# Three chained attentions on eight cores: first weights with the norm columns, and another order in the last group

### Which function is being tuned?

```python
# x: (128, 64, 128), ctx: (128, 64, 96), mask: (128, 64)
x = cross_attention(ln1(x), ln1(x), wq1, wk1, wv1, wo1, bo1) + x      # 16 heads of 64
x = cross_attention(ln2(x), ctx, wq2, wk2, wv2, wo2, bo2) + x         # 16 heads of 64
x = geglu_ffn(ln3(x), w_geglu, b_geglu, w_ffout, b_ffout) + x         # h * gelu(gate), 512 wide
...
score = einsum('bhqd,bhkd->bhqk', Q, K) / sqrt(128)                   # 8 heads of 128, keys from ctx
attn = softmax(where(mask, score, -inf))
out = einsum('bhqk,bhkd->bqhd', attn, V).reshape(B, -1, H * D) @ Wo + x
return (out - mean(out)) * rsqrt(var(out) + EPS) * gamma + beta
```

### Which lines change?

The six norm columns and the bias columns of the FFN are stored ahead of the query and key weights, so that they arrive with the first quarter, and their own transfers are gone. ScalarE splits the second quarter after it has rounded the first rows (it did so before). Six filler products of the identity follow the transposes of the first rows. The low parts of the value weights are taken by GpSimd in step -1, slot 3, not by VectorE in slot 1. At the end, the residuals of the group before last are added in slot 1 of the last step, ahead of the scaling of the group before it; for the last two groups TensorE adds the residual rows (a product with the identity), ScalarE copies the odd heads out, and VectorE adds the even ones in two passes. Centring moves to right behind the statistics, all four groups have output rows and statistics of their own, and turns and values of the last step alternate.

```diff
+FIRST_FILL = 6
+def joined(v):
+    return LAST_STEP - 1 <= v <= LAST_STEP
 def norm_slots(m):
...
-    return (ready, 3), (ready + 1, 0 if m < END_NORM else 1)
+    if m < END_NORM:
+        return (ready, 3), (ready + 1, 0)
+    return ((ready, 3), (ready + 1, 1)) if ready < LAST_STEP else ((ready, 1), (ready + 1, 3))
...
+    if (v, s) == (LAST_STEP, 2):
+        return [("value", u, 0), *turns(u - 1), ("value", u, 1), *turns(u)]
...
             for n in range(QK_SPLITS):
-                at = slice(4 * n, 4 * n + 4)
-                sp.dma_start(raw_self[:, at, :], t["wqk1"].rearrange("p (k n) -> p k n", k=16)[:, at, :]).then_inc(self_loaded[n], 16)
-                if n == 0:
-                    sp.dma_start(norm_cols[:, :], t["norm_cols"]).then_inc(cols_loaded, 16)
+                at = slice(COLS + 4 * n * P if n else 0, COLS + (4 * n + 4) * P)
+                sp.dma_start(first[:, at], t["wqk1"][:, at]).then_inc(self_loaded[n], 16)
...
+                if joined(v):
+                    for e in range(2):
+                        part = slice(64 * e, 64 * e + 64)
+                        pe.matmul(last_bank(u)[0:64, e * HALF + p * D:e * HALF + (p + 1) * D], ident[part, part],
+                                  x[part, group(v) * TPG + p, :], start=True, stop=False)
...
                         head(("head", v + 2))
+                        if v + 2 == SELF.first:
+                            for _ in range(FIRST_FILL):
+                                pe.matmul(ps_o[:, 0:P], ident[:, :], ident[:, :], start=True, stop=True)
...
+            def odd_heads(v, tiles):
+                g, n, at = group(v), len(tiles), tiles[0] * D
+                act.wait_ge(pv_done, pv_total(2 * v + tiles[-1]))
+                for e in range(2):
+                    copy(flat(orow[64 * e:64 * e + 64, g, tiles[0]:tiles[0] + n, :]),
+                         last_bank(2 * v + tiles[-1] if n < TPG else 2 * v)[64:128, e * HALF + at:e * HALF + at + n * D]).then_inc(odd_copied, 1)
...
             split_self(0)
-            split_self(1)
...
+                    if (v, s) == (LAST_STEP, 1):
+                        odd_heads(v - 1, range(TPG))
+                    if (v, s) == (LAST_STEP + 1, 2):
+                        for m in TAIL_NORMS:
+                            odd_heads(v - 1, norm_tiles(m))
                     if (v, s) == (-2, 3):
+                        split_self(1)
                         split_self(2)
                         split_self(3)
-                    if (v, s) == (-1, 1):
+                    if (v, s) == (-1, 3):
                         split_self(4)
                         split_self(5)
...
+                if joined(v):
+                    for e in range(2):
+                        dst = flat(orow[64 * e:64 * e + 64, g, tiles[0]:tiles[0] + n, :])
+                        dve.wait_ge(odd_copied, odd_total(g, tiles) + e + 1)
+                        ins = dve.tensor_tensor(dst, bank[0:64, e * HALF + at:e * HALF + at + n * D], dst, ALU.add)
+                    ins.then_inc(resid_done, 1)
+                    return
...
+                        if (v, s) == (LAST_STEP, 1):
+                            last_residual(v - 1, range(TPG))
...
                     if rows_for is not None and rows_for >= END_NORM:
-                        centre(rows_for)
                         scale_out(rows_for)
+                    if stats_of is not None and stats_of >= END_NORM:
+                        centre(stats_of)
+                    if (v, s) == (LAST_STEP + 1, 3):
+                        for m in TAIL_NORMS:
+                            centre(m)
+                            scale_out(m)
...
-                    if (v, s) == (-1, 1):
-                        split_self(4)
-                        split_self(5)
...
+                    if (v, s) == (-1, 3):
+                        split_values(0)
+                        split_values(1)
```

More of the change, by code:

```diff
@@ L92 @@
 FFN_NORM, END_NORM = 2 * NG, 3 * NG
+LAST_STEP = LAST.first + NG - 1
+def joined(v):
+    return LAST_STEP - 1 <= v <= LAST_STEP
 def norm_slots(m):
@@ L98, in norm_slots @@
     ready = m - FFN_NORM + CROSS.first + 1 if m < END_NORM else m - END_NORM + LAST.first + 1
-    return (ready, 3), (ready + 1, 0 if m < END_NORM else 1)
+    if m < END_NORM:
+        return (ready, 3), (ready + 1, 0)
+    return ((ready, 3), (ready + 1, 1)) if ready < LAST_STEP else ((ready, 1), (ready + 1, 3))
 NORMS = range(END_NORM + NG - 1)
 TAIL_NORMS = range(END_NORM + NG - 1, END_NORM + NG + 1)
-LAST_STEP = LAST.first + NG - 1
 FFN_NORMS = range(FFN_NORM, END_NORM)
@@ L118, in norm_tiles, with stat_set @@
     return range(m - TAIL_NORMS[0], m - TAIL_NORMS[0] + 1) if m in TAIL_NORMS else range(TPG)
+def stat_set(m):
+    return 0 if m < END_NORM else 1 + norm_group(m)
 def stats_total(m):
@@ L204 @@
 SELF_SPLITS, QK_SPLITS = 6, 4
+COLS, BIAS_COL = 16, 8
 SPLITS = {(0, 3): ("ctx", 0), (1, 0): ("ctx", 1), (1, 1): ("q", 0), (1, 2): ("k", 0), (1, 3): ("q", 1), (2, 0): ("k", 1),
@@ L272, in build @@
         stats = sb("stats", [P, TPG, 6])
-        moments = sb("moments", [P, TPG, 2])
-        rstd = sb("rstd", [P, TPG])
-        varp = sb("varp", [P, TPG])
+        moments = sb("moments", [P, 1 + NG, TPG, 2])
+        rstd = sb("rstd", [P, 1 + NG, TPG])
+        varp = sb("varp", [P, 1 + NG, TPG])
         eps = sb("eps", [P, TPG])
@@ L286, in build @@
         gate_t = sb("gate_t", [P, FC, TOK])
-        orow = sb("orow", [P, 2, TPG, D])
+        orow = sb("orow", [P, NG, TPG, D])
         w_split = {a.name: hi_lo(f"w_{a.name}", [P, 24, P]) for a in (SELF, CROSS)}
@@ L295, in build @@
         wf_t = sb("wf_t", [P, FC, P])
-        norm_cols = sb("norm_cols", [P, len(NORM_COLS)])
         vecs = sb("vecs", [P, len(VECS), D])
-        cols = sb("cols", [P, 2 * FC])
-        raw_a, raw_b = sb("raw_a", [P, 24 * P]), sb("raw_b", [P, 24 * P])
+        first = sb("raw_a", [P, COLS + 24 * P])
+        raw_a, raw_b = first[:, COLS:COLS + 24 * P], sb("raw_b", [P, 24 * P])
+        norm_cols, cols = first[:, 0:len(NORM_COLS)], first[:, BIAS_COL:BIAS_COL + 2 * FC]
         def views(buf, *parts):
@@ L326, in build @@
         x_first, x_second, x_rest = sem("x_first"), sem("x_second"), sem("x_rest")
-        cols_loaded, vecs_loaded, mask_loaded, ctx_loaded = sem("cols_loaded"), sem("vecs_loaded"), sem("mask_loaded"), sem("ctx_loaded")
+        vecs_loaded, mask_loaded, ctx_loaded = sem("vecs_loaded"), sem("mask_loaded"), sem("ctx_loaded")
         scaled = sem("scaled")
@@ L331, in build @@
         last_loaded, ffn_loaded = sem("last_loaded"), sem("ffn_loaded")
-        out_sent = [sem("out_sent0"), sem("out_sent1")]
+        out_sent = sem("out_sent")
         ident_ready, const_ready, mask_step = sem("ident_ready"), sem("const_ready"), sem("mask_step")
         ones_ready = sem("ones_ready")
-        self_high, self_low = sem("self_high"), sem("self_low")
+        self_high, self_low, values_low = sem("self_high"), sem("self_low"), sem("values_low")
         split_high, split_low = sem("split_high"), sem("split_low")
@@ L341, in build @@
         pv_done, ot_copied = sem("pv_done"), sem("ot_copied")
-        half_added, resid_done = sem("half_added"), sem("resid_done")
+        half_added, odd_copied, resid_done = sem("half_added"), sem("odd_copied"), sem("resid_done")
         stat, var_ready, scaled_ready, rstd_ready = sem("stat"), sem("var_ready"), sem("scaled_ready"), sem("rstd_ready")
@@ L369, in last_bank, with odd_total @@
             return ps_s if u == UNITS - 1 else ps_o
+        def odd_total(g, tiles):
+            return 2 * (g + 1 - (NG - 1) + tiles[0])
         def tokens(v, batch, n):
@@ L444, in _ @@
             sp.dma_start(mask_i, t["mask"].rearrange("(a b) s -> a (b s)", a=1)).then_inc(mask_loaded, 16)
-            sp.dma_start(cols[:, :], t["b_geglu"]).then_inc(ffn_loaded, 16)
             sp.dma_start(wf_t[:, :, :], t["w_ffout"].rearrange("p (k n) -> p k n", k=FC)).then_inc(ffn_loaded, 16)
             sp.wait_ge(scores_done, scores_total(4))
-            sp.wait_ge(self_low, SELF_SPLITS)
+            sp.wait_ge(self_low, QK_SPLITS)
+            sp.wait_ge(values_low, SELF_SPLITS - QK_SPLITS)
             for dst, name in ((wq_last, "wq3"), (wk_last, "wk3"), (wv_last, "wv3")):
@@ L459, in _ @@
                 sp.wait_ge(rows_ready, m + 1)
[L460 to L463, removed]
+                sp.dma_start(orows[:, g * TPG + tiles[0]:g * TPG + tiles[-1] + 1, :], orow[:, g, tiles[0]:tiles[-1] + 1, :])\
+                    .then_inc(out_sent, 16)
+            sp.wait_ge(out_sent, 16 * (NG + 1))
         @block.tensor
@@ L509, in down @@
                 if f == 0:
-                    pe.wait_ge(ffn_loaded, 32)
+                    pe.wait_ge(ffn_loaded, 16)
                 ring_read(pe, [("up", f, 0), ("up", f, 1)])
@@ L587, in values @@
                 a = attn(v)
-                if u == 2 * SELF.first and h == 0:
-                    pe.wait_ge(self_low, SELF_SPLITS)
```

(60 more changed lines are left out.)

### What does the profiler show before the change?

One profiled execution on the slowest core, in us unless ns is written; L12 is line 12 of the kernel. 1 busy time (PEld: TensorE's weight loads), 2 busy tenths in 40 slices (PEclk: granted clock), 3 DMA queues, 4 the chain that ended last, 5 costly groups with the idle time before them and its releaser, 6 DMA issues.

```text
span 243.9 us, 8794 instructions; the slowest of 8 cores (242.8 to 244.3 us)
## 1 busy us (share of the span) xinstructions
PE 225.1 (92%) x3844; PEld 208.1 (85%) x3844; DVE 168.9 (69%) x351; ACT 143.9 (59%) x238; POOL 78.8 (32%) x88
## 2 busy tenths in 40 slices
PE   6298999999999999999999999999999999999930
PEld 6197889999999999999999899799999989988730
DVE  2478976986956848566686556657672766788985
ACT  2444697768758758466684596359257448354610
POOL 2010756365454351430512402160431212132412
PEclk9679999999999999999999999999999999999996
DMA  5913607006004000000000000000000000000010
GB/s 102 329 54 116 169 7 173 3 4 215 5 12 163 7 3 0 3 3 3 4 3 4 3 3 0 3 3 3 3 0 3 4 0 3 3 3 22 4 40 25
DMA packets 6056, 9.16 MB, mean 38 GB/s; under 512 B 1761, under 2 KB 3809, under 8 KB 6018
## 3 DMA queue, kind: packets, MB, share of 16 engines
q1 hardware_dynamic: 6018, 8.60, 12.2%
HBM read 8.07 MB, written 0.52 MB: 35 GB/s over the span
## 4 chain that ended last, share of the span: by engine, by line
PE 83%; DVE 9%; DMA 3%; issue 2%; ACT 1%; POOL 0%; POOLq 0%; SPq 0%; DVEq 0%
PE ps_ring L225 15%; PE ps_ring L227 13%; PE ps_ring L226 13%; PE ps_ring L641 12%; PE ps_o L612 7%; PE ps_ring L581 7%; PE ps_s L555 6%; PE ps_ring L515 3%; PE ps_s L570 3%; DMA raw_a<-in_wqk 3%; PE ps_o L627 2%; DVE orow L905 2%; PE ps_ring L484 2%; PE ps_ring L491 1%; DVE prob L971 1%
## 5 line engine op out<-in xcount | busy, mean ns | idle before, releaser
L1082 POOL TENSOR_TENSOR prob<-prob,ssum 128x1024 f32<-128x1024 f32 (+1 forms) x24 | 38.8, 1617 | 93.9 <-DVE ssum L978 93.9
L734 ACT ACTIVATE qk<-ps_ring 128x512 f32<-128x512 f32 (+1 forms) x65 | 38.4, 593 | 15.1 <-PE ps_ring L227 13.6
L964 DVE TENSOR_REDUCE smax<-ps_s 128x16 f32<-128x1024 f32 (+1 forms) x24 | 25.1, 1045 | 16.7 <-PE ps_s L555 13.0
L734 ACT ACTIVATE ot<-ps_o 128x1024 f32<-128x1024 f32 x16 | 16.4, 1024 | 27.6 <-PE ps_o L612 27.6
L734 ACT ACTIVATE vt<-ps_ring 128x512 f32<-128x512 f32 x48 | 27.8, 596 | 3.9 <-PE ps_ring L227 3.1
L976 DVE TENSOR_REDUCE ssum<-prob 128x16 f32<-128x1024 f32 (+1 forms) x24 | 24.7, 1031 | 6.3 <-ACT prob L766 6.1
L971 DVE TENSOR_TENSOR prob<-ps_s,smax 128x1024 f32<-128x1024 f32 (+1 forms) x24 | 25.1, 1045 | 0.7
L766 ACT ACTIVATE prob<-prob 128x1024 f32<-128x1024 f32 (+1 forms) x24 | 22.0, 918 | 5.0 <-DVE prob L971 4.9
L225 PE MATMUL ps_ring<-xt_hi,w_self_lo 128*128 128x256 f32 x64 | 19.9, 311 | 5.1 <-DVE xt_lo L837 5.1
L581 PE MATMUL ps_ring<-ident,prob 128*128 128x128 f32 x160 | 21.5, 274 | 0.0
L581 PEld LDWEIGHTS ps_ring<-ident,prob 128*128 128x128 f32 x160 | 18.1, 140 | 1.0
(11 more groups left out here) (122 smaller groups left out, 582.9 us busy)
## 6 DMA issues: line engine op xcount, KB each, us to landing
raw_a<-in_wqk SPq DMA_DIRECT2D x4, 256.0 KB, 6.9
raw_a<-in_wv SPq DMA_DIRECT2D x1, 512.0 KB, 7.3
wo_self<-in_wo SPq DMA_DIRECT2D x1, 512.0 KB, 7.8
raw_b<-in_wq SPq DMA_DIRECT2D x1, 512.0 KB, 5.1
wo_cross<-in_wo SPq DMA_DIRECT2D x1, 512.0 KB, 4.8
raw_a<-in_wq SPq DMA_DIRECT2D x1, 512.0 KB, 4.0
raw_b<-in_w_geglu SPq DMA_DIRECT2D x1, 512.0 KB, 4.9
raw_b<-in_wo SPq DMA_DIRECT2D x1, 512.0 KB, 5.8
```

The lines of the kernel that those rows point to most:

```text
L734: return act.activation(dst, src, ACT.Copy)
L964: dve.tensor_reduce(top, ps, AX_X, ALU.max).then_inc(max_done, 1)
L1082: pool.tensor_tensor(p, p, ssum[:, u % 2, 0:a.heads].unsqueeze(2).to_broadcast([P, a.heads, SEQ]), ALU.mult).then_inc(prob_ready, 1)
```

### What were the times without the change?

| | before |
|---|---|
| time, median of 3 runs | 247.11 us (246.65 to 247.82) |
| profiled execution: time; span of the slowest core | 247.42 us; 244.3 us |
| spans of the cores; granted clock | 242.8 to 244.3 us; 0.967 to 0.986 |
| busy TensorE, VectorE, ScalarE, GpSimd | 92%, 69%, 59%, 32% |
| chain that ended last | TensorE 83%, VectorE 9%, transfers 3% |
| stretch 12 to 14 us | 11 products of TensorE, granted clock 0.50 |
| stretch 16 to 18 us | 20 products of TensorE, granted clock 1.00 |

### What was predicted before the run?

TensorE was taken to bound the kernel from about 22 to 222 us, with the change acting at both ends. 247.1 less 2.5 (head) less 3.3 (tail) gave about 241.2 us, between 238.8 and 243.8.

### What happened to the run time?

Run time went down by 3.4%.

The changed kernel takes 239.2 us (238.91 to 239.25) against 247.47 us (246.65 to 248.4) for the kernel before, run beside it: a ratio of 0.9661, 95% interval 0.9614 to 0.9708. The forecast was 241.2 us, between 238.8 and 243.8, so the time lies inside the range, near its lower end. The profiled execution took 239.16 us. The spans of its cores are 235.9 to 237.2 us and the clocks 0.993 to 0.999; before they were 242.8 to 244.3 us and 0.967 to 0.986. Now and then some of the cores run at a mean clock of 0.81 to 0.88 and take far longer; such executions are left out of every time and ratio and such cores out of every span, and for the kernel with the value splits put back, which had no other execution, the spans of its remaining cores stand in for a time.

A forecast was written before the change was run, and what follows sets the result against it.

The forecast's parts named there:

- 2.5 us gained at the start: Head: first query product near 8 instead of 11.58 us, third query output near 11.5 instead of 14.1; put at 2.5 us.
- 3.3 at the end: Tail: last products end near 235, not 236.4; last VectorE pass near 238.4 instead of 241.90; put at 3.3 us.
- unchanged middle: Between the two ends, where TensorE bounds the kernel from about 22 to 222 us: should only shift.
- the order and the joined sums: End: group 2's residuals first and two passes left, done near 232 us, before TensorE overwrites the bank (234.44 before).
- The fear that ScalarE's copies would queue: End: ScalarE's odd-head copies queue among its other copies, given as reason for putting the tail at 3.3 us.
- The way to a slower kernel: ScalarE's extra copies and GpSimd's value splits delay TensorE's operands, clock at 0.50 eats the head: about 248.5 us; slower 0.02.
- the failed step: Start: first query product waits until 11.58 us because ScalarE splits the second quarter (landing 10.16) before rounding; afterwards near 8.
- the tiny norm transfer as a possible brake: Start: if it holds the other transfers back between 4 and 8 us, the head gains up to 4 us.
- Moving the value splits to GpSimd: Start: two value splits, 1.20 us, leave VectorE's chain; counted within the head's 2.5 us.
- The fillers, which the prediction left open: Start: filler products may or may not keep the clock up; at 0.50, part of the head is given back.

### Why was the prediction right, and where it was wrong?

The forecast was 241.2 us, from 2.5 us gained at the start and 3.3 at the end (taken from 247.1, these make 241.3); 239.2 us was measured. The direction, the range and the picture of the two ends with an unchanged middle held. The end came out by the mechanism that was forecast. The start gave more than forecast, and by another cause than the one given, so that part of the agreement is luck.

The slowest core's span fell by 7.5 us, from 244.7 to 237.2 (the times lie 8.3 us apart; in later runs the kernel before took 246.7 to 246.8 us). The kernel with the changed start and the old end took 242.2 us: the start is worth 4.3 us of the slowest core's span and 3.7 of the median core's, the end 3.2 and 3.7. The largest single parts are the new order at the end, 2.9 us, and the row pitch of the first weights, 2.0 us. The two profiled executions agree: on each core of the kernel before, the span is 224.1 to 224.3 us longer than the start of its first scores, in the changed kernel 220.3 to 220.7, while the first scores move on average from 19.3 to 16.0 us.

The end was read rightly. The prediction had the residuals of the group before last stand in front of TensorE's last products, and expected the order and the joined sums to give 3.3 us. From the last joint scores to the last scaling the stretch fell from 15.82 to 12.00 us, 3.82 us. On the clock of the kernel before it expected the residuals to be done near 232 and the last scaling to start near 238.4; counted from the same maximum, both came there (231.8 and 238.1). With the residuals added in four passes again, but in the new order, the stretch was 12.90: the order and what comes with it give 2.92 us, of which 1.89 are TensorE's earlier start on the last products; the join with the odd heads on ScalarE gives 0.90 us. The fear that ScalarE's copies would queue was small money: VectorE waits 0.55 and 0.76 us for them. The way to a slower kernel, 248.5 us by a sum that the prediction does not show, did not come.

At the start the failed step is the claim that the first product moves up because ScalarE no longer splits the second quarter ahead of the first rows. It took the landing of that quarter, 10.16 us, as given. With that order put back in the changed kernel nothing was lost (238.25 us, ratio 0.9664 as with the change). The reason is that the second quarter no longer comes late: it is split by about 8.2 us on every core, where the kernel before had it at 8.8 to 10.2 on the cores that did not already wait for the first. The prediction had also offered the tiny norm transfer as a possible brake; with that transfer put back the time stayed at 238.8 us.

The main cause at the start is one that the diff does not name. Sixteen columns stored ahead of the weights make their rows 8,256 bytes apart instead of 8,192. The kernel before with this pitch and nothing else took 245.0 us against 246.8, ratio 0.9924, and the rates of the eight cores between 4 and 6 us summed to 1,583 GB/s instead of 691. The changed kernel with the old pitch and the small transfers took 241.0 us. With the new pitch the small transfer put back cost nothing, and the pitch alone, with the old transfer, won 2.0 us of the slowest core's span: so the pitch is enough by itself. Whether the small transfer does harm at the old pitch was not tried, nor was another padding; and the padding also moves what is stored behind these weights, which was not told apart. Why memory answers slowly at 8,192 bytes was not measured.

What the late landing costs the slowest core goes in good part through TensorE's clock. In the kernel before all eight cores run at 0.50 for 3 to 7 us between about 8 and 17 us; in the changed kernel none does. In the changed kernel with the old pitch four cores got their first quarter after 7 us: two fell to 0.50 and were the slowest, at 240.3 and 238.5 us, and two stayed at 1.00 and ended at 237.1 and 236.8, like cores of the changed kernel. That this kernel's 241.0 us is nearly the forecast is therefore no proof of the forecast's start: its slowest core is one on which the order does not help.

The Trainium skill, page "DMA: Bandwidth & Descriptors", section "Latency and other measured facts", has an entry on row pitch: copies with row pitches of 2 MiB and more run slower than at 512 KiB, and at 4 MiB a pad of 4 KiB restores the rate where one of 192 bytes does not. This case agrees that a pitch can halve a rate and differs in size: the pitch is 8 KiB and 64 bytes of padding were enough. The section "Specifications" of that page asks for at least 512 bytes per transfer for full rate, which concerns the transfer's own rate; the tiny norm transfer, 24 bytes per row, is far below it, and putting it back cost the kernel no time.

The other part of the start was undersized. Moving the value splits to GpSimd was given as 1.20 us off VectorE's chain, within a total of 2.5. Put back on VectorE they cost the median core 1.7 us: the 1.20 us in the chain, and on one core TensorE's clock at 0.55 for two microseconds behind it; where the rest goes on cores whose clock stays up is open. The fillers, which the prediction left open, are worth 0.1 us of the median core's span and 1.0 us of the slowest core's (238.2 without, 237.2 with). Without them three of eight cores fell to 0.50 for some 3 us in the profiled execution, but its slowest core, at 237.0 us, was no slower than the changed kernel's, so the clock is not shown to be the cause of the 1.0 us. By the median core the parts make up the start: the pitch 2.1 us, the value splits 1.7 and the fillers 0.1, against 3.7 for the start alone; the order adds nothing once the pitch is right.

The claim that the middle only shifts held within half a microsecond: the lead at the first scores was 3.65 us on the profiled slowest cores (20.14 to 16.49), that at the last joint scores 3.17 us (224.86 to 221.69).

### What carries over to other kernels?

Before reordering engines around a late transfer, ask why it is late. A hole in the rates while all cores load, as here between 4 and 6 us, is a reason to try another row pitch for the tensor in memory, which here cost 16 padded columns and no instruction. The time of an eight-core kernel is that of its unluckiest core, so compare the landing of the first transfers, and TensorE's clock behind it, on every core: here half of the cores were held by the first quarter and half by the second, and the slowest core's chain alone shows one of the two. And when two edits meet one stall, test each against the full change: with the old pitch the new order brought the first product to 7.8 to 8.2 us on four cores, with the new pitch it brought nothing.

### What did the hardware show that was not expected?

- Between 4 and 6 us, while all eight cores load rows of 2,048 bytes, their transfers moved 645 and 691 GB/s in all in the two kernels profiled with a row pitch of 8,192 bytes, and 1,418 to 1,583 GB/s in the eight with 8,256.
- The slow start is shared unevenly: of the eight cores of the kernel before, four had the first quarter split from 4.4 to 4.6 us and the second from 8.8 to 10.2, the other four had both from 7.3 to 8.2 us.
- Whether TensorE's clock falls in a short gap differs between cores of one execution: in the changed kernel without its six filler products, three cores fell to 0.50 after gaps of 1.7 to 2.3 us, and five stayed at 1.00 after gaps of 1.6 to 2.2 us.
